# First loop: the normalising work moves to GpSimd, ScalarE weighs the first state into PSUM and makes three copies

## The chip, the cores and the metric

One core of a Trainium2 chip runs the whole kernel in one launch. The metric is the device time of that core in microseconds, lower is better. Five engines work side by side, each in the order of its own instruction queue: TensorE (PE, its weight loads PEld), VectorE (DVE), ScalarE (ACT), GpSimd (POOL) and SyncE (SP), which only issues transfers here. They wait for each other by semaphores alone.

## What is computed

Six layers act on x (128 batches of 32 rows, 256 wide) with a context of 257 rows for each batch. The first loop, the only one that the change touches, holds the first two layers and the keys of the fourth:

```python
x = x + _L0_xattn_ref(ctx_1024, _layernorm(x), wq, wk, wv)        # softmax attention over 257 rows
x = x + _L0_attn_ref(_layernorm(x), W_in, b_in, W_gate, ...)      # selective scan, 16 states
# inside the scan:  h = h*exp(A*d_t) + (x_t*d_t)*B_mat ;  y_t = h @ c0 ;  out = gate*(y + x*D) @ W_out.T
# in the fourth layer, from the context alone:
k = relu(ctx @ Wk + bk) + EPS ;  k = k / sp
k = k**3 / norm(k**3) * norm(k)                                   # for each row
kv = einsum('bhjc,bhjd->bhcd', k, v) ;  ks = k.sum(axis=2)
```

## The kernel before

The first loop is a software pipeline of 37 steps. In step G the attention of block A = G (four batches, 128 rows) runs beside the end of the keys of block C = G − 1, the scan of J = G − 4 and the rest of the scan of Z = G − 5. A scan unit J is one of four 128-channel blocks of a group of four blocks, 512 columns wide, so the 32 units are 8 groups times 4. From step 4 to step 31 all parts run together. Every engine has one function for a step (`pe_step`, `dve_step`, `act_step`, `pool_step`) that writes its instructions in a fixed order by hand, so nothing overtakes anything on an engine.

The scan of a unit: ScalarE makes the decays of 16 states (L761), VectorE runs the recurrences (L1024, two states in a call of `dve_scan`), and the states are weighed and summed in three ways. Pairs 1 to 5 are weighed in place by ScalarE (`act_weigh`, L770) and added up by GpSimd in `yac` (`pool_add`, L928 and L931, then `pool_join`, L936). Pairs 6 and 7 are weighed by VectorE into the PSUM bank `ps_y` (L1046, L1043). Pair 0 starts that bank: TensorE multiplies its first state with a diagonal matrix of weights (`pe_states`, L640; the diagonals are built once by `dve_diagonals`), and VectorE adds its second (L1031). VectorE then adds `yac` to the sum (L1142, behind the join) and multiplies by the gate (L1153). On TensorE every fourth step also holds the output projection of a group (L661, two parts, which VectorE adds at L1063), and the step before it the query projection of the next group (L556).

The keys of a block: TensorE projects them (L582), VectorE clamps them into `kcube` (L1056, `dve_keys`), ScalarE squares them with row sums (L783), GpSimd cubes them (L921, `pool_cube`), ScalarE squares the cubes for the other sum (L790), GpSimd makes the ratio of the two norms (L911 and L915, `pool_ratio`, once for a pair of batches), ScalarE multiplies the rows in place (L801, `act_normalise`, four instructions for a pair), and TensorE makes the products with the context (L594, `pe_gram`) and the sums of the keys (L620). Those sums are copied by VectorE to `kse` (L1193) for TensorE to transpose (L630).

The attention of a block: scores (L570), softmax by ScalarE (L831), the transposed probabilities copied by VectorE to `pT` (L1106), the product (L710), the result transposed again and copied by VectorE to `oT` (L1149), the value projection (L730), the new x (L1164). Then comes the layer norm of the next layer: VectorE's statistics (L1170 to L1177, semaphore `x_var`), GpSimd's reciprocal root and shift (L964 to L967, semaphore `nbias_ready`), and ScalarE's `lnh` (L899), which TensorE transposes in the next step (L682).

GpSimd's order in a step is: the fourth sum of the last unit (L931), the ratio of the second key pair (L911), cube 0, the fifth sum, the join (L936), cube 1, the ratio of the first key pair, the first sum (L928), xb (L958), L964 to L967, the second sum, cube 2, L983, the third sum, cube 3.

Of the kernel before, what the change touches and what calls it, by code (L numbers as in the profile page):

```python
# [11 lines left out]
ALU = mybir.AluOpType  # L12
# [22 lines left out]
BY_PE = tuple(q for q in range(NPAIR) if q not in BY_POOL and q not in BY_DVE)  # L35
NPE = len(BY_PE)
# [88 lines left out]
def big_home(v, k):  # L125
# [11 lines left out]
    ("rinv_ready", NG), ("y_state", NACC * NG), ("scan_done", NST * NG), ("decay_ready", NST * NG), ("y_full", NPE * NG))  # L137
# [3 lines left out]
def loop1_tiles(sb):  # L141
# [42 lines left out]
    diag = sb("diag", [P, CB, P])  # L184
# [31 lines left out]
def prologue1(nc, a, v, sem):  # L216
    (ident, isp, nhalf, roots, ones, kv_all, ks_all, m_qk, wv, w_k, wv1, w_pT, w_oT, kbias, ones_b, epi, bout, cols, a_neg,
     w_st, d_vec, b_x, b_gh, db_x, left_n, pairmask, diag, abuf, gL, gP, yg, qT, delta, dx) = (v[k] for k in (
        "ident isp nhalf roots ones kv_all ks_all m_qk wv w_k wv1 w_pT w_oT kbias ones_b epi bout cols a_neg "
        "w_st d_vec b_x b_gh db_x left_n pairmask diag abuf gL gP yg qT delta dx").split())  # L220
# [16 lines left out]
    v["in_mask"], v["in_w"], v["s_left"], v["s_diag"] = in_mask, in_w, s_left, sem("pro_diag")  # L237
# [211 lines left out]
def main1(nc, a, v, prep):  # L449
    (ident, ones, nhalf, roots, kv_all, ks_all, cx, cT, m_qk, wv, w_k, wv1, w_pT, w_oT, kbias, ones_b, epi, bout, a_neg, w_st, d_vec,  # L450
     b_x, b_dl, b_gh, db_x, left_n, pairmask, diag, kcube, ksq, junk, s26, rat, rk, Gs, kvt, kse, xcur, xT, qT, bst, mv0, mv1,
# [3 lines left out]
            "b_x b_dl b_gh db_x left_n pairmask diag kcube ksq junk s26 rat rk Gs kvt kse xcur xT qT bst mv0 mv1 "  # L455
# [103 lines left out]
    def pe_scores(pe, G):  # L559
        pe.wait_ge(S["cT_in"][G % 2], 16 * (G // 2 + 1))  # L560
        if G % SG == 0:
            pe.wait_ge(S["pj_act"], act_took("q", 2 * (G // SG) + 1))
        if G >= 2:
            pe.wait_ge(S["kse_ready"], G - 1)
        if G:
            pe.wait_ge(S["p_ready"], G)
        for dc in range(DC):
            for b in range(GB):
                t0 = (G % SG * GB + b) * T
                last = pe.matmul(ps_s[b * T:(b + 1) * T, 0:L], qT[:, dc, t0:t0 + T], cT[G % 2][:, b, dc, :],  # L570
                                 start=(dc == 0), stop=(dc == DC - 1), skip_group_check=True)
        last.then_inc(S["s_full"], 1)
# [25 lines left out]
    def pe_finish(pe, G):  # L598
        pe.wait_ge(S["gs_ready"], GB * (G + 1))
        if G:  # L600
            pe.wait_ge(S["kvt_ready"], G)
        fin = ps_f[:, 0:D].rearrange("p (b c e) -> p b c e", b=GB, c=DC)
        for half in range(2):
            for dc in range(DC):
                for r in range(4):
                    f0 = half * P + r * T
                    last = pe.matmul(fin[r * T:(r + 1) * T, :, half, :], wv1[:, dc, f0:f0 + T],
                                     Gs[:, dc, :, f0:f0 + T], start=(dc == 0), stop=(dc == DC - 1),
                                     skip_group_check=True)
        last.then_inc(S["fin_full"], 1)  # L610
# [21 lines left out]

    def pe_states(pe, J, q):
        k = BY_PE.index(q)
        if k == 0 and J == 0:
            pe.wait_ge(v["s_diag"], CB)
        pe.wait_ge(S["scan_done"], NST * J + 2 * q + 1)
        if J:
            pe.wait_ge(S["y_read"], J)
        pe.matmul(ps_y[:, :], diag[:, J % CB, :], pe_home(J, q)[:, 0, :], start=True, stop=True).then_inc(S["y_full"], 1)  # L640
# [23 lines left out]
    def pe_step(pe, G):  # L664
# [19 lines left out]
        A, C, J, Z, g, sc = at(G - 1)  # L684
        if J is not None:
            pe_states(pe, J, 0)
        A, C, J, Z, g, sc = at(G)
# [60 lines left out]
    def pe_home(J, q):  # L748
        return gL[0]

# [4 lines left out]
    def act_decay(act, J, q):  # L755
        if q == 0:
            act.wait_ge(S["pj_act"], act_took("delta", J))
        for i in range(2):
            if q >= 2 or J:
# [3 lines left out]
                           scale=a_neg[:, J % CB, 2 * q + i:2 * q + i + 1]).then_inc(S["decay_ready"], 1)  # L763

# [28 lines left out]
    def act_normalise(act, G, pair):  # L793
        k = 2 * G + pair
        act.wait_ge(S["rk_ready"], k + 1)
        act.wait_ge(S["s6_ready"], 2 * (k + 1))
        for i in range(2):
            N = G * GB + 2 * pair + i
            t = kcube[N % RING]
            for j in range(2):  # L800
                last = act.activation(t[:, j, :], t[:, j, :], ACT.Copy, scale=rk[k % 2][:, 2 * i + j:2 * i + j + 1])  # L801
            last.then_inc(S["kn_ready"], 1)

    def act_gram(act, G, b):
        N = G * GB + b
        act.wait_ge(S["g_full"], N + 1)
        if G and b == 0:
            act.wait_ge(S["fin_full"], G)
        act.activation(Gs[:, :, b, :], b3(ps_g, DC), ACT.Copy).then_inc(S["gs_ready"], 1)  # L809

# [6 lines left out]
    def act_step(act, G):  # L817
# [31 lines left out]
        if C is not None:  # L849
            act_gram(act, C, 1)  # L850
            act_normalise(act, C, 1)
# [42 lines left out]
        if A is not None:  # L894
            act_gram(act, A, 0)
            act.wait_ge(S["nbias_ready"], A + 1)
            if A:
                act.wait_ge(S["hT_full"], A)
            act.activation(lnh[:, :], xcur[A % 2][:, :], ACT.Identity, bias=nbias[:, 0:1],  # L899
                           scale=rstd1[:, 0:1]).then_inc(S["lnh_ready"], 1)  # L900
# [6 lines left out]
    def pool_ratio(pool, G, pair):  # L907
# [7 lines left out]
        pool.tensor_tensor(rk[p][:, :], rat[p][:, 0:4], rat[p][:, 4:8], ALU.mult).then_inc(S["rk_ready"], 1)  # L915

# [21 lines left out]
    def pool_step(pool, G):  # L938
# [3 lines left out]
        if C is not None:  # L942
            pool_ratio(pool, C, 1)
        if A is not None:
# [15 lines left out]
        if A is not None:  # L960
# [6 lines left out]
            pool.tensor_tensor(nbias[:, :], nbias[:, :], rstd1[:, :], ALU.mult).then_inc(S["nbias_ready"], 1)  # L967
        if J is not None:
# [28 lines left out]
    def dve_scan(dve, J, q):  # L997
# [7 lines left out]
        elif q in BY_PE:  # L1005
            k = BY_PE.index(q)
            dst = pe_home(J, q)
# [18 lines left out]
    def dve_weigh_first(dve, Z):  # L1026

        n = 2 * BY_PE[0] + 1
        dve.wait_ge(S["y_full"], Z + 1)
        dve.wait_ge(S["scan_done"], NST * Z + n + 1)  # L1030
        dve.scalar_tensor_tensor(out=ps_y[:, :], in0=pe_home(Z, BY_PE[0])[:, 1, :], scalar=w_st[:, Z % CB, n:n + 1], in1=ps_y[:, :],  # L1031
# [33 lines left out]
    def dve_step(dve, G):  # L1065
# [36 lines left out]
        if A is not None:  # L1102
            dve.wait_ge(S["pT_full"], A + 1)
            if A:
                dve.wait_ge(S["pv_full"], A)
            dve.tensor_copy(pT[:, :], ps_m[:, 0:2 * P]).then_inc(S["pT_ready"], 1)  # L1106
# [38 lines left out]
        if A is not None:  # L1145
            dve.wait_ge(S["oT_full"], A + 1)
            if A:
                dve.wait_ge(S["o_full"], A)
            dve.tensor_copy(oT[:, :, :], b3(ps_m[:, 0:D], DC)).then_inc(S["oT_ready"], 1)  # L1149
# [36 lines left out]
        if C is not None:  # L1186
# [4 lines left out]
            if C:  # L1191
                dve.wait_ge(S["kst_full"], C)
            dve.tensor_copy(kse[:, :], ps_f[:, D:2 * D]).then_inc(S["kse_ready"], 1)  # L1193
# [8 lines left out]

    def dve_diagonals(dve):
        n = 2 * BY_PE[0]
        for cb in range(CB):
            dve.tensor_scalar(diag[:, cb, :], ident[:, :], w_st[:, cb, n:n + 1], None, ALU.mult).then_inc(v["s_diag"], 1)

    with nc.Block() as block:
# [43 lines left out]
        def _(dve):  # L1252
            dve_stats0(dve, 0)
            dve.wait_ge(v["in_mask"], 32)
            for G in range(-1, STEPS + 1):
# [7 lines left out]
                if G == 2:  # L1263
                    dve_diagonals(dve)
# [934 lines left out]
```

## Time and profile before

| | before |
|---|---|
| runs, us | 1789.62, 1793.94, 1785.12 (median 1789.62) |
| span of the profiled execution, us | 1792.2 |
| instructions in it | 41870 |
| busy, us | PE 1626.6, DVE 1510.3, ACT 1498.2, POOL 1204.1 |
| first loop | up to about 1100 us of the span |

The span is that of one execution, so sums are made against 1792.2 us and compared with the median by their difference. Idle time of an engine costs nothing unless it is the one that the end waits for, so the loop is read step by step: which engine has no idle time in a step, and which waits end last in it. A step is counted from one start of L1120 on VectorE (once a step) to the next.

### The profile page before, as it was taken

What the parts mean: (1) busy time and instruction counts of PE and PEld (TensorE: products, weight loads), DVE (VectorE), ACT (ScalarE), POOL (GpSimd) and SP (SyncE); (2) the same over time, 40 slices, a digit from 0 to 9 for tenths busy, and PEclk for the clock granted to TensorE, in tenths of its full rate; (3) what the DMA queues carried; (4) which work ended last, traced back from release to release, by engine and by line L of the source; (5) the groups of instructions that cost most, each with busy time, mean ns of one, the idle gap of its engine ahead of it and who ended that gap; (6) DMA issues with size and microseconds to landing.
All of it is one profiled execution on the core that took longest, in us unless ns stands there. A gap on an engine that the chain in (4) does not pass through costs nothing. (4 is left out here: it accounts for less than half of the span.)

```text
span 1792.2 us, 41870 instructions
## 1 busy us (share of the span) xinstructions
PE 1626.6 (91%) x13936; PEld 1117.8 (62%) x13967; DVE 1510.3 (84%) x2798; ACT 1498.2 (84%) x3471; POOL 1204.1 (67%) x1430
## 2 busy tenths in 40 slices
PE   7999999999999999999999853779999999999974
PEld 4666566565665666566565521557777777777752
DVE  5439999999999999999999999556888888888853
ACT  4569999999999999999999968136888888888864
POOL 2537767677676776767767654177888888878752
PEclk9999999999999999999999966898999999999976
DMA  9413122122231321223122130000000000000000
GB/s 261 133 63 118 54 85 99 54 101 83 72 111 54 107 77 60 100 77 107 54 68 81 48 117 0 15 12 8 17 18 12 17 15 15 15 15 15 12 7 13
DMA packets 54227, 107.11 MB, mean 60 GB/s; under 512 B 8401, under 2 KB 30929, under 8 KB 49233
## 3 DMA queue, kind: packets, MB, share of 16 engines
q1 hardware_dynamic: 54096, 105.51, 18.0%
q8 instruction: 66, 1.08, 0.2%
q14 instruction: 65, 0.52, 0.1%
HBM read 96.97 MB, written 8.52 MB: 59 GB/s over the span
## 5 line engine op out<-in xcount | busy, mean ns | idle before, releaser
L761 ACT ACTIVATE abuf<-delta,cols 128x496 f32<-128x496 f32 x512 | 331.2, 705 | 4.1 <-DVE yac L1024 3.0
L931 POOL TENSOR_TENSOR yac<-yac,gP 128x1024 f32<-128x1024 f32 x128 | 302.8, 2365 | 33.3 <-ACT gP L770 31.7
L1024 DVE TENSOR_TENSOR_SCAN gP<-abuf,ps_s 128x512 f32<-128x512 f32 x256 | 296.3, 1201 | 0.4 <-POOL yac L931 0.4
L582 PE MATMUL ps_kv<-w_k,cT 128*128 128x256 f32 x1024 | 255.4, 392 | 0.0
L594 PE MATMUL ps_kv<-kcube,cx 128*128 128x256 f32 x1024 | 249.3, 386 | 0.6 <-ACT kcube L801 0.5
L651 PE MATMUL ps_kv<-hT,w_pT 128*128 128x512 f32 x384 | 190.9, 621 | 45.3 <-ACT delta L846 35.9
L921 POOL TENSOR_TENSOR kcube<-kcube,ksq 128x512 f32<-128x512 f32 x128 | 166.1, 1298 | 93.7 <-ACT ksq L783 93.7
L594 PEld LDWEIGHTS ps_kv<-kcube,cx 128*128 128x128 f32 x1024 | 190.5, 191 | 58.9 <-issue 28.7
L582 PEld LDWEIGHTS ps_kv<-w_k,cT 128*128 128x128 f32 x1024 | 184.1, 190 | 49.1 <-issue 29.2
L770 ACT ACTIVATE gP<-gP,cols 128x512 f32<-128x512 f32 x256 | 170.2, 717 | 0.0
L911 POOL TENSOR_TENSOR rat<-s,roots 128x8 f32<-128x8 f32 x64 | 105.9, 1655 | 93.8 <-ACT junk L790 93.8
L1024 DVE TENSOR_TENSOR_SCAN gL<-abuf,ps_s 128x512 f32<-128x512 f32 x128 | 148.7, 1203 | 1.7 <-ACT abuf L761 1.6
L651 PEld LDWEIGHTS ps_kv<-hT,w_pT 128*128 128x128 f32 x384 | 70.4, 196 | 113.9 <-issue 49.8
L1599 PE MATMUL ps_t<-pjT,gT 128*128 128x256 f32 x512 | 119.5, 387 | 0.0
L801 ACT ACTIVATE kcube<-kcube,rk 128x256 f32<-128x256 f32 x256 | 109.2, 508 | 4.1 <-POOL rk L915 4.1
L1599 PEld LDWEIGHTS ps_t<-pjT,gT 128*128 128x128 f32 x512 | 95.7, 191 | 24.2 <-issue 11.9
L783 ACT ACTIVATE ksq<-kcube 128x256 f32<-128x256 f32 x256 | 103.5, 409 | 8.2 <-DVE kcube L1056 8.2
L790 ACT ACTIVATE junk<-kcube 128x256 bf16<-128x256 f32 x256 | 103.9, 411 | 4.6 <-POOL kcube L921 4.6
L1056 DVE TENSOR_TENSOR kcube<-ps_kv,epi 128x512 f32<-128x512 f32 x128 | 87.2, 681 | 24.1 <-PE ps_kv L582 24.1
L809 ACT ACTIVATE Gs<-ps_kv 128x512 f32<-128x512 f32 x128 | 75.3, 588 | 22.4 <-PE ps_kv L594 22.4
L1939 DVE TENSOR_TENSOR kTm<-kTe,mask 128x1024 f32<-128x1024 f32 x32 | 50.4, 1574 | 29.8 <-ACT kTe L1769 29.8
L1024 DVE TENSOR_TENSOR_SCAN gV<-abuf,ps_s 128x512 f32<-128x512 f32 x64 | 74.4, 1204 | 0.3
(327 smaller groups left out, 4056.0 us busy)
## 6 DMA issues: line engine op xcount, KB each, us to landing
cT<-in_h_ctxT SPq DMA_DIRECT2D x32, 1028.0 KB, 7.4
cx<-in_ctx SPq DMA_DIRECT2D x32, 1024.0 KB, 5.4
xT<-in_h_xT SPq DMA_DIRECT2D x8, 512.0 KB, 3.7
xcur<-in_x SPq DMA_DIRECT2D x32, 128.0 KB, 2.1
left_n<-in_ctx SPq DMA_DIRECT2D x128, 32.0 KB, 1.9
x_mid<-xb SPq DMA_DIRECT2D x16, 256.0 KB, 2.4
x_c<-x_mid SPq DMA_DIRECT2D x32, 128.0 KB, 2.0
out<-y SPq DMA_DIRECT2D x32, 128.0 KB, 1.7
```

The costliest lines, as they stand in the source:

```text
L582: last = pe.matmul(bank[:, j * D:(j + 1) * D], cT[G % 2][:, b, dc, j * P:(j + 1) * P], w_k[:, dc, :], start=False, stop=(dc == DC - 1), sk ...
L594: last = pe.matmul(ps_g[:, dc * D:(dc + 1) * D], cx[G % 2][:, b, j, dc * P:(dc + 1) * P], kcube[N % RING][:, j, :], start=(j == 0), stop=( ...
L651: last = pe.matmul(ps_p, w_pT[:, dc, r * P:(r + 1) * P], hT[s % 2][:, dc, :], start=(dc == 0), stop=(dc == DC - 1))
L761: act.activation(abuf[q % 2][:, i, :].rearrange("p (b t) -> p b t", t=T)[:, :, 1:T], delta[J % 2][:, :].rearrange("p (b t) -> p b t", t=T) ...
L770: last = act.activation(t[:, i, :], t[:, i, :], ACT.Copy, scale=w_st[:, J % CB, 2 * q + i:2 * q + i + 1])
L790: last = act.activation(junk[:, j, :], kcube[N % RING][:, j, :], ACT.Square, accum_out=s26[p][:, 4 + 2 * k + j:5 + 2 * k + j])
L801: last = act.activation(t[:, j, :], t[:, j, :], ACT.Copy, scale=rk[k % 2][:, 2 * i + j:2 * i + j + 1])
L911: pool.tensor_tensor(rat[p][:, :], s26[p][:, :], roots[:, :], ALU.pow).then_inc(S["rat_ready"], 1)
L921: pool.tensor_tensor(t[:, :, :], t[:, :, :], ksq[:, :, :], ALU.mult).then_inc(S["k3_ready"], 1)
L931: pool.tensor_tensor(yac[:, :, :], yac[:, :, :], pool_home(q)[:, :, :], ALU.add).then_inc(S["pacc_done"], 1)
L1024: dve.tensor_tensor_scan(dst[:, i, :], abuf[q % 2][:, i, :], ps_u[:, :], 0.0, ALU.mult, ALU.add).then_inc(S["scan_done"], 1)
L1599: last = pe.matmul(ps_c1[:, 0:D], gT[:, f, :], W["pjT"][:, f, :], start=(f == 0), stop=(f == FC - 1))
```

## The change

Eight edits, all in the first loop:

- The first state of pair 0 is weighed by ScalarE straight into `ps_y` (`act_first_state`, behind the decays of pair 3), instead of by TensorE's product with the diagonal. The diagonals go away.
- The keys are normalised by GpSimd (`pool_normalise`, each behind its ratio) instead of ScalarE.
- `lnh` is made by GpSimd, right behind `nbias`, instead of ScalarE.
- The copies to `pT`, `oT` and `kse` are made by ScalarE (`act_probabilities`, `act_attended`, `act_key_sums`) instead of VectorE.
- TensorE waits for `kvt_ready` ahead of the scores and for `kse_ready` ahead of `pe_finish`, as the two halves of that PSUM bank are now read by two engines.

```diff
 def pe_scores(pe, G):
         if G >= 2:
             pe.wait_ge(S["kse_ready"], G - 1)
+            pe.wait_ge(S["kvt_ready"], G - 1)
 def pe_finish(pe, G):
         pe.wait_ge(S["gs_ready"], GB * (G + 1))
+        pe.wait_ge(S["kse_ready"], G + 1)
-    def pe_states(pe, J, q):
...
-        pe.matmul(ps_y[:, :], diag[:, J % CB, :], pe_home(J, q)[:, 0, :], start=True, stop=True).then_inc(S["y_full"], 1)
+    def act_first_state(act, J):
+        n = 2 * FIRST
+        act.wait_ge(S["scan_done"], NST * J + n + 1)
+        if J:
+            act.wait_ge(S["y_read"], J)
+        act.activation(ps_y[:, :], gL[0][:, 0, :], ACT.Copy, scale=w_st[:, J % CB, n:n + 1]).then_inc(S["y_full"], 1)
-    def act_normalise(act, G, pair):
...
-                last = act.activation(t[:, j, :], t[:, j, :], ACT.Copy, scale=rk[k % 2][:, 2 * i + j:2 * i + j + 1])
+    def act_probabilities(act, A):
...
+        act.activation(pT[:, :], ps_m[:, 0:2 * P], ACT.Copy).then_inc(S["pT_ready"], 1)
+    def act_attended(act, A):
...
+        act.activation(oT[:, :, :], b3(ps_m[:, 0:D], DC), ACT.Copy).then_inc(S["oT_ready"], 1)
+    def act_key_sums(act, C):
...
+        act.activation(kse[:, :], ps_f[:, D:2 * D], ACT.Copy).then_inc(S["kse_ready"], 1)
 def act_step(act, G):
             act_gram(act, C, 1)
-            act_normalise(act, C, 1)
+        if A is not None:
+            act_probabilities(act, A)
...
             act_decay(act, J, 2)
+        if A is not None:
+            act_attended(act, A)
...
             act_decay(act, J, 3)
+            act_first_state(act, J)
             act_weigh(act, J, 1)
         if C is not None:
             act_gram(act, C, 3)
-        if A is not None:
-            act_normalise(act, A, 0)
+            act_key_sums(act, C)
...
-            act.activation(lnh[:, :], xcur[A % 2][:, :], ACT.Identity, bias=nbias[:, 0:1],
-                           scale=rstd1[:, 0:1]).then_inc(S["lnh_ready"], 1)
+    def pool_normalise(pool, G, pair):
+        k = 2 * G + pair
+        pool.wait_ge(S["rk_ready"], k + 1)
+        pool.wait_ge(S["s6_ready"], 2 * (k + 1))
+        for i in range(2):
+            N = G * GB + 2 * pair + i
+            t = kcube[N % RING]
+            for j in range(2):
+                last = pool.tensor_scalar(t[:, j, :], t[:, j, :], rk[k % 2][:, 2 * i + j:2 * i + j + 1], 1.0, ALU.mult, ALU.mult)
+            last.then_inc(S["kn_ready"], 1)
 def pool_step(pool, G):
             pool_ratio(pool, C, 1)
+            pool_normalise(pool, C, 1)
...
             pool_ratio(pool, A, 0)
+            pool_normalise(pool, A, 0)
...
             pool.tensor_tensor(nbias[:, :], nbias[:, :], rstd1[:, :], ALU.mult).then_inc(S["nbias_ready"], 1)
+            pool.wait_ge(S["nbias_ready"], A + 1)
+            if A:
+                pool.wait_ge(S["hT_full"], A)
+            pool.tensor_scalar(lnh[:, :], xcur[A % 2][:, :], rstd1[:, 0:1], nbias[:, 0:1], ALU.mult, ALU.add).then_inc(S["lnh_ready"], 1)
 def dve_step(dve, G):
-            dve.tensor_copy(pT[:, :], ps_m[:, 0:2 * P]).then_inc(S["pT_ready"], 1)
...
-            dve.tensor_copy(oT[:, :, :], b3(ps_m[:, 0:D], DC)).then_inc(S["oT_ready"], 1)
...
-            dve.tensor_copy(kse[:, :], ps_f[:, D:2 * D]).then_inc(S["kse_ready"], 1)
```

## Rows read from the trace of the kernel before

**Rows 1.** The page: busy time, share of the span and instructions of each engine.

```profile
PE 1626.6 (91%) x13936; PEld 1117.8 (62%) x13967; DVE 1510.3 (84%) x2798; ACT 1498.2 (84%) x3471; POOL 1204.1 (67%) x1430
```

**Rows 2.** Four steps: stretch, length, busy us (instructions) by engine, PEclk, DMA, GB/s.

```profile
506.19:541.65 35.46, 35.46 (x215) 24.51 (x207) 31.84 (x50) 31.94 (x82) 24.28 (x21) 1.00 0.29 97
541.65:572.46 30.81, 29.20 (x175) 18.11 (x176) 30.22 (x48) 29.98 (x75) 21.74 (x19) 1.00 0.22 78
572.46:603.32 30.86, 29.16 (x175) 18.02 (x176) 30.27 (x49) 30.31 (x78) 22.55 (x20) 1.00 0.22 77
603.32:634.71 31.39, 31.39 (x182) 19.59 (x181) 30.31 (x48) 31.07 (x79) 22.27 (x20) 1.00 0.23 77
```

**Rows 3.** Waits of GpSimd, step from 541.65: total us, times, longest.

```profile
POOL kcube L921 <- ACT ksq L783: 3.1, 1, 3.1
POOL rat L911 <- ACT junk L790: 3.0, 1, 3.0
POOL nbias L964 <- DVE ve L1177: 2.0, 1, 2.0
POOL yac L928 <- ACT yac L770: 0.4, 1, 0.4
```

**Rows 4.** Timeline of VectorE, plain step: start us, length us, engine, line, operation.

```profile
543.61 0.68 DVE L1142 TENSOR_TENSOR yg<-yg,yac 128x512 f32<-128x512 f32 x1
...
546.45 0.40 DVE L1149 COPY oT<-ps_m 128x256 f32<-128x256 f32 x1
546.77 0.68 DVE L1153 SCALAR_TENSOR_TENSOR yg<-gate,yg 128x512 f32<-128x512 f32 x1
...
574.42 0.69 DVE L1142 TENSOR_TENSOR yg<-yg,yac 128x512 f32<-128x512 f32 x1
```

**Rows 5.** Timeline of GpSimd, the same step and the start of the next.

```profile
556.00 0.23 POOL L964 TENSOR_TENSOR nbias<-mv,nhalf 128x1 f32<-128x1 f32 x1 [2.03 <-DVE ve L1177]
...
569.08 1.28 POOL L921 TENSOR_TENSOR kcube<-kcube,ksq 128x512 f32<-128x512 f32 x1
...
572.76 1.27 POOL L936 TENSOR_TENSOR yac<-yac 128x512 f32<-128x512 f32 x1
```

**Rows 6.** Timeline of TensorE around the product with the diagonal.

```profile
561.18 1.02 PE L640 MATMUL ps_t<-gL,diag 128*128 128x512 f32 x2
562.04 1.89 PE L594 MATMUL ps_kv<-kcube,cx 128*128 128x256 f32 x8
```

**Rows 7.** Timeline of ScalarE: a copy out of PSUM, and four normalising instructions.

```profile
538.30 0.58 ACT L809 ACTIVATE Gs<-ps_kv 128x512 f32<-128x512 f32 x1
538.78 1.70 ACT L801 ACTIVATE kcube<-kcube,rk 128x256 f32<-128x256 f32 x4
```

**Rows 8.** GpSimd's operations of 128x256: duration ns min/median/max, first and last start.

```profile
L1836 POOL COPY x4b<-x x32: 397/398/400, 1201.9 to 1751.3; 128x256 f32<-128x256 f32 x32
L958 POOL TENSOR_TENSOR xb<-xcur,bout x32: 724/734/746, 54.6 to 1028.9; 128x256 f32<-128x256 f32 x32
```

**Rows 9.** Waits of VectorE in the long step.

```profile
DVE kvt L1190 <- PE ps_c L607: 2.1, 1, 2.1
DVE xb L1063 <- PE ps_kv L661: 1.0, 1, 1.0
```

**Rows 10.** Durations of two lines (as rows 8), and L1136 beside the join.

```profile
L1136 DVE SCALAR_TENSOR_TENSOR kv_all<-kvt,pairmask,kv_all x32: 343/347/1130, 75.4 to 1046.4; 128x128 f32<-128x128 f32 x32
L921 POOL TENSOR_TENSOR kcube<-kcube,ksq x128: 1264/1274/4020, 29.1 to 1009.9; 128x512 f32<-128x512 f32 x128
507.89 0.64 DVE L1136 SCALAR_TENSOR_TENSOR kv_all<-kvt,pairmask,kv_all 128x128 f32<-128x128 f32 x1
```

**Rows 11.** Timeline of ScalarE and of GpSimd, from L790 to cube 1.

```profile
506.42 0.43 ACT L790 ACTIVATE junk<-kcube 128x256 bf16<-128x256 f32 x1
507.10 1.27 POOL L936 TENSOR_TENSOR yac<-yac 128x512 f32<-128x512 f32 x1
510.09 1.28 POOL L921 TENSOR_TENSOR kcube<-kcube,ksq 128x512 f32<-128x512 f32 x1 [1.71 <-ACT ksq L783]
```

More of the change, by code:

```diff
@@ L34 @@
 BY_DVE = (6, 7)
-BY_PE = tuple(q for q in range(NPAIR) if q not in BY_POOL and q not in BY_DVE)
-NPE = len(BY_PE)
+FIRST = 0
 NADD = len(BY_POOL)
@@ L631, in pe_sums @@
         last.then_inc(S["kst_full"], 1)
-    def pe_states(pe, J, q):
[L634 to L639, printed above, removed]
-        pe.matmul(ps_y[:, :], diag[:, J % CB, :], pe_home(J, q)[:, 0, :], start=True, stop=True).then_inc(S["y_full"], 1)
     def pe_project(pe, kind, J):
@@ L683, in pe_step @@
             last.then_inc(S["hT_full"], 1)
[L684 to L687, printed above, removed]
         if C is not None:
@@ L791, in act_square @@
             last.then_inc(S["s6_ready"], 1)
-    def act_normalise(act, G, pair):
[L794 to L800, printed above, removed]
-                last = act.activation(t[:, j, :], t[:, j, :], ACT.Copy, scale=rk[k % 2][:, 2 * i + j:2 * i + j + 1])
-            last.then_inc(S["kn_ready"], 1)
     def act_gram(act, G, b):
@@ L809, in act_gram @@
         act.activation(Gs[:, :, b, :], b3(ps_g, DC), ACT.Copy).then_inc(S["gs_ready"], 1)
+    def act_probabilities(act, A):
+        act.wait_ge(S["pT_full"], A + 1)
+        if A:
+            act.wait_ge(S["pv_full"], A)
+        act.activation(pT[:, :], ps_m[:, 0:2 * P], ACT.Copy).then_inc(S["pT_ready"], 1)
+    def act_attended(act, A):
+        act.wait_ge(S["oT_full"], A + 1)
+        if A:
+            act.wait_ge(S["o_full"], A)
+        act.activation(oT[:, :, :], b3(ps_m[:, 0:D], DC), ACT.Copy).then_inc(S["oT_ready"], 1)
+    def act_key_sums(act, C):
+        act.wait_ge(S["kse_full"], C + 1)
+        if C:
+            act.wait_ge(S["kst_full"], C)
+        act.activation(kse[:, :], ps_f[:, D:2 * D], ACT.Copy).then_inc(S["kse_ready"], 1)
     def act_query(act, s, ec):
@@ L868, in act_step @@
             act_decay(act, J, 2)
+        if A is not None:
+            act_attended(act, A)
+        if J is not None:
             act.wait_ge(S["pj_full"], filled("gate", J))
@@ L1004, in dve_scan @@
                 dve.wait_ge(S["y_read"], J)
-        elif q in BY_PE:
-            k = BY_PE.index(q)
-            dst = pe_home(J, q)
+        elif q == FIRST:
+            dst = gL[0]
             if J:
@@ L1026, in dve_weigh_first @@
     def dve_weigh_first(dve, Z):
-        n = 2 * BY_PE[0] + 1
+        n = 2 * FIRST + 1
         dve.wait_ge(S["y_full"], Z + 1)
         dve.wait_ge(S["scan_done"], NST * Z + n + 1)
-        dve.scalar_tensor_tensor(out=ps_y[:, :], in0=pe_home(Z, BY_PE[0])[:, 1, :], scalar=w_st[:, Z % CB, n:n + 1], in1=ps_y[:, :],
+        dve.scalar_tensor_tensor(out=ps_y[:, :], in0=gL[0][:, 1, :], scalar=w_st[:, Z % CB, n:n + 1], in1=ps_y[:, :],
                                  op0=ALU.mult, op1=ALU.add).then_inc(S["y_state"], 1)
@@ L1144, in dve_step @@
             dve_scan(dve, J, 0)
[L1145 to L1148, printed above, removed]
-            dve.tensor_copy(oT[:, :, :], b3(ps_m[:, 0:D], DC)).then_inc(S["oT_ready"], 1)
         if Z is not None:
@@ L1201, in dve_step @@
             dve_keys(dve, A, 3)
[L1203 to L1206, printed above, removed]
     with nc.Block() as block:
```

26 lines of the change are left out of this document (7 added, 19 removed).

## The prediction, made before the change was timed

> **What bounds the kernel now.** I read the page first: over the whole span TensorE, VectorE and ScalarE are all busy for most of the time, GpSimd for 67% [rows 1]. That says nothing of who decides, so I cut the first loop into its steps, from one start of L1120 to the next. Four steps are one period: 35.46, 30.81, 30.86 and 31.39 us, 128.5 us together [rows 2]. The reader is to see who has no idle time in each. In the long step, which also holds the output projection, and in the last, which holds the query projection, TensorE is busy for all of it (35.46 of 35.46, 31.39 of 31.39). In the two plain steps TensorE has about 1.7 us to spare, and VectorE is busy for 30.22 of 30.81 us: VectorE sets them. ScalarE is close behind it (29.98 and 30.31 us), and GpSimd is busy for about 22 us. By these shares the change looks sound: it takes work off the three full engines and gives it to the one with 8 to 9 us to spare.
>
> So the question is where that spare time lies. GpSimd's waits in a plain step are 3.1 us for L783, 3.0 us for L790, 2.0 us for L1177 and 0.4 us for L770, 8.5 us in all [rows 3]. In the order of its queue (pool_step) all four stand between the end of `pool_join` and the start of L964: before the second cube, before the second ratio, before `pool_add(J, 1)` and before L964. From L964 on, through the end of the step and the first third of the next, to the end of the join, it has no wait worth a row. That is one half of a ring that closes once in a step, and it is the view on which I build:
>
> - VectorE: from L1142, which waits for the join, through scans 0 to 3 to L1177, which releases L964: 543.61 to 556.00, so 12.39 us [rows 4, 5].
> - GpSimd: from L964 at 556.00 to the end of the join at 572.76 + 1.27 = 574.03: 18.03 us [rows 5].
> - VectorE's next L1142 starts at 574.42 [rows 4]. The join had been done for 0.39 us.
>
> The ring is thus 12.39 + 18.03, and some 0.05 us for the release of L1142 (an estimate): 30.47 us in a step of 30.81. GpSimd, idle for over a quarter of the step, is 0.34 us short of setting it.
>
> **The change, part by part.**
>
> *TensorE* loses the product with the diagonal, L640: it starts at 561.18 and the next line at 562.04, 0.86 us a step [rows 6]. It is worth that in the two steps that TensorE fills, and nothing elsewhere.
>
> *VectorE* loses three copies out of PSUM. That of oT takes 546.45 to 546.77, 0.32 us from start to start [rows 4]; the other two have the same shape, so 0.95 us a step. Its column in a plain step falls from 30.81 to 29.86. The building of the diagonals, four small instructions in one early step, I cost at nothing.
>
> *ScalarE* loses eight normalising instructions, four of which take 1.70 us (L801), and the one for lnh. It gains three copies of 128x256 out of PSUM, each at most L809's 0.58 us, which is twice as wide, and one 128x512 pass into PSUM, which no row shows; the nearest is L809, the same width out of PSUM, so I take 0.6 and twice that as the upper bound [rows 7]. Against the 3.4 us of normalising alone it is at least 0.5 us lighter, and it was not the bound. Its waits for `first_state` and the copies are for work done long before at those places (the scan half a step ahead, transposes of the line before), so I cost them at nothing; behind them in its queue stand the decays, and one that came late would cost VectorE its next scan.
>
> *GpSimd* gains nine one-input instructions of 128x256: eight to normalise, one for lnh. None of this kind is in the trace. Bounds: a copy of that shape takes 0.40 us (L1836), a two-input operation 0.73 us (L958) [rows 8]. I take 0.50: it reads one tensor as the copy does, and has two multiplications and a column of scalars besides. Nine are 4.5 us, which is less than the 8.5 us of waits. But what counts is the place:
>
> - `pool_normalise(A, 0)`, four of them, stands behind the second ratio and ahead of `pool_add(J, 1)`. After it come 0.4 and 2.0 us of waits, so its 2.0 us are hidden but for little.
> - lnh stands behind L967, inside the ring, and waits for its own engine's nbias first (some 0.1 us, an estimate).
> - `pool_normalise(C, 1)`, four of them, stands behind the ratio (L911, L915) and ahead of the cube at 569.08, inside the ring [rows 5]. Behind it are queued the cube (for which ScalarE waits before it makes dx), the last sum and the join, for which VectorE waits at L1142.
>
> So five of nine lengthen the ring: 30.47 − 0.32 (the copy of oT lay on its VectorE half; the other two copies did not) + 0.1 + 5 × 0.50 = 32.7 us. At the copy's price it is 32.2, at that of a two-input operation 33.9. VectorE's own 29.86 us are then no longer the bound, and the 0.95 us saved there turn into a wait before L1142.
>
> The steps: the two plain ones go from 30.8 to 32.7 (+1.9 each), that with the queries from 31.4 to 32.7 (+1.3). The long one gains: VectorE lost 2.1 us in it before L1190 and 1.0 us before L1063 to TensorE [rows 9], and a VectorE that comes later through the ring meets a TensorE which is no longer behind. Its bounds are the ring alone, 32.7, and TensorE's chain as it was less L640, 35.46 − 0.86 = 34.6. I take 33.1: VectorE's 31.84 us of work less 0.95, and 2.2 us of waits left. Four steps are then 3 × 32.7 + 33.1 = 131.2 against 128.5: +2.7. This period runs six times (steps 8 to 31): +16. Steps 4 to 7 have no output projection and so no gain: 3 × 1.9 + 1.3 = +7. Before and behind these the scan and the attention don't run together, and I take no difference. Sum: +23 us. The profiled execution spans 1792.2 us, the median of the runs is 1789.6; added to the median this is 1813 us.
>
> *Where VectorE and GpSimd meet.* L1136, which reads two tensors from SBUF, takes 0.35 us in the median and 1.13 at most; it takes 0.64 us at 507.89, where the join of GpSimd (507.10 to 508.37) was still running, and ends 0.16 us behind it. A cube on GpSimd, L921, has taken 4.02 us instead of 1.27 [rows 10, 11]. In the old order L1142 always ran while GpSimd waited for L783. When the ring binds, GpSimd goes from the join straight to the next cube, and L1142, which reads two SBUF tensors and starts at the same moment, can stand behind it for about 1 us: by L1136's row it would end some 0.15 us plus its own 0.3 after the cube. Both are counted from the first cube of the step. ScalarE, freed by it, needs 510.09 − 506.42 = 3.67 us from L790 to the next cube's release [rows 11]; GpSimd's sum and join end 574.03 − (569.08 + 1.28) = 3.67 us after it [rows 5]. I cannot tell which is first. If it is the cube, 1.0 us is added to every step. The Trainium skill, SBUF — State Buffer, section "Who interferes with whom", has this as a rule: a VectorE instruction with two SBUF inputs contends with a GpSimd instruction that reads SBUF, and whichever starts first holds the shared pair for its whole length. The two lines agree with it [rows 10].
>
> The Trainium skill, GPSIMD Engine Reference, section 3.1, puts a GpSimd loop with up to two arithmetic operations per element at 1.03 cycles per element; as an estimate by that page the new instruction costs what the copy does, and the sum would be that of the bound at 0.40.
>
> **The rivals.**
>
> A. *The ring*, as above: 1813 us. From the bounds of the price, 1802 (0.40: +1.2 six times, +5) to 1844 (0.73: 33.9 in all steps, +7.1 six times, +11).
>
> B. *The ring, and L1142 behind the cube in every step*: 33.7 in all four, 134.8 against 128.5, six times +6.3 and +11 for steps 4 to 7: 1838 us. For it: what L1136 and L921 show [rows 10]. Against it: the tie in the start, and that a late ScalarE gives the port to L1142.
>
> C. *Ring at the copy's price, and the long step gives most of it back*: 32.2 in all four steps, 128.8, no more than +0.3 six times and +5: 1796 us.
>
> D. *The shares are right and the new work is hidden*, faster: VectorE sets the plain steps with 29.86, TensorE the others with 30.53 and 34.6; 124.9 against 128.5, −3.6 six times and −3.7: 1764 us. Its place is the stretch of GpSimd from L964 to the join. It decides if five new instructions there cost less than 0.34 + 0.32 − 0.1 us together for the step to stay at 30.8, so 0.11 us each; the cheapest GpSimd row of this shape is 0.40. What speaks for it is that I read the ring from one step and could have taken a wait for ScalarE in it for GpSimd's own time. That the change doesn't do what it says I rule out: each moved instruction is in the diff.
>
> **How the numbers follow.** A 0.55, B 0.18, C 0.15, D 0.12. The time is A's. The range reaches down to C and up past B: 1794 to 1844; D stays outside. About 0.5% (9 us) is what a measurement of this kernel can tell from no change: slower by more in A and B, 0.73; within it in C, 0.15; faster in D, 0.12.
>
> **What would show it.** Right: plain steps of 32 to 33 us from L1120 to L1120; a wait of VectorE before L1142 for L936, about 2.8 us in each plain step, which is not there now; GpSimd without a wait from L964 to the join; no wait before L630 any more; the long step shorter than 35.46. L1142 longer than 0.7 us shows B. Wrong: GpSimd's new instructions under 0.4 us or over 0.73; plain steps at or below 30.8; waits of VectorE before the scans (then ScalarE's new order decides, which I cost at nothing).

## The result, and the profile after

| | before | after |
|---|---|---|
| runs, us | median 1789.2 (1785.1 to 1793.9) | median 1843.3 (1838.3 to 1848.1) |
| ratio of the times | | 1.0304, 95% interval 1.0275 to 1.0332 |
| span of the profiled execution, us | 1792.2 | 1836.4 |

The change makes the kernel 3.0% slower, 54 us by the medians, where 23 us (1.3%) were forecast: the right way and inside the range, but with more than double the forecast loss. The busy row of the page after, which answers to [rows 1]:

```profile
PE 1609.7 (88%) x13872; PEld 1111.5 (61%) x13903; DVE 1525.3 (83%) x2698; ACT 1430.0 (78%) x3311; POOL 1337.6 (73%) x1718
```

GpSimd has 133 us more, as it should. But VectorE, which lost about a hundred copies of 0.4 us, has 15 us *more* busy time. Two instructions of its own have become longer: L1152 (L1142 before) and L1146 (L1136 before), which stands ahead of it; their rows are below. Four steps, cut at L1130 (L1120 before), answer to [rows 2]:

```profile
525.54:561.29 35.75, 35.75 (x223) 24.92 (x223) 30.62 (x45) 29.23 (x74) 28.72 (x29) 1.00 0.30 97
561.29:591.71 30.42, 28.00 (x159) 17.75 (x161) 29.35 (x46) 27.47 (x68) 24.10 (x28) 0.94 0.23 79
591.71:625.68 33.97, 29.73 (x176) 18.46 (x178) 31.42 (x43) 28.49 (x72) 27.00 (x29) 0.95 0.19 71
625.68:658.87 33.19, 31.03 (x184) 19.40 (x187) 31.27 (x44) 29.46 (x74) 26.22 (x29) 1.00 0.22 72
```

This period is 133.3 us instead of 128.5; the six periods differ, from 133.3 to 136.0 us, with a mean of 134.7. In the third and fourth step no engine is busy all the time: a ring of waits sets them, not a full engine. The ring in the timeline, first VectorE, then GpSimd, in a step of 33.83 us (it answers to [rows 4, 5]):

```profile
461.14 1.71 DVE L1152 TENSOR_TENSOR yg<-yg,yac 128x512 f32<-128x512 f32 x1 [1.31 <-POOL yac L945]
...
473.99 0.15 DVE L1182 TENSOR_SCALAR ve<-mv 128x1 f32<-128x1 f32 x1
```

```profile
459.76 1.28 POOL L945 TENSOR_TENSOR yac<-yac 128x512 f32<-128x512 f32 x1
461.04 1.27 POOL L930 TENSOR_TENSOR kcube<-kcube,ksq 128x512 f32<-128x512 f32 x1
...
474.23 0.23 POOL L975 TENSOR_TENSOR nbias<-mv,nhalf 128x1 f32<-128x1 f32 x1 [0.79 <-DVE ve L1182]
...
475.34 0.55 POOL L982 TENSOR_SCALAR lnh<-xcur,rstd,nbias 128x256 f32<-128x256 f32 x1
475.85 2.36 POOL L940 TENSOR_TENSOR yac<-yac,gP 128x1024 f32<-128x1024 f32 x1
...
488.09 1.84 POOL L923 TENSOR_SCALAR kcube<-kcube,rk 128x256 f32<-128x256 f32 x4
489.89 1.28 POOL L930 TENSOR_TENSOR kcube<-kcube,ksq 128x512 f32<-128x512 f32 x1
```

Read it so: VectorE waits for the join (L945), from L1152 to L975 it is 474.23 − 461.14 = 13.09 us, and from L975 to the end of the next join, a step of 33.83 us after 459.76 + 1.28 = 461.04, it is 494.87 − 474.23 = 20.64 us. The next cube of GpSimd starts at 461.04, L1152 at 461.14: the cube comes 0.1 us first, and L1152 takes 1.71 us instead of 0.69. VectorE's wait before it is 1.31 us, not the 2.8 that the prediction named, because L1146 beside GpSimd's sum (L940, 457.32 to 459.69) runs from 457.91 to 459.83, 1.92 us instead of 0.35, and fills the rest. The waits of GpSimd in this step answer to [rows 3]:

```profile
POOL rat L909 <- ACT junk L782: 5.3, 1, 5.3
POOL nbias L975 <- DVE ve L1182: 0.8, 1, 0.8
POOL yac L940 <- ACT gP L762: 0.2, 1, 0.2
```

GpSimd still waits 6 us in a step that it sets, all but 0.2 of it outside the stretch from L975 to the join. Prices of the new instructions, and all L1152 and L1146 (durations min/median/max in ns), as [rows 8, 10]:

```profile
L923 POOL TENSOR_SCALAR kcube<-kcube,rk x256: 474/478/483, 34.8 to 1061.8; 128x256 f32<-128x256 f32 x128
L982 POOL TENSOR_SCALAR lnh<-xcur,rstd,nbias x32: 548/549/552, 37.7 to 1047.7; 128x256 f32<-128x256 f32 x32
L1152 DVE TENSOR_TENSOR yg<-yg,yac x32: 682/1696/1728, 158.1 to 1170.4; 128x512 f32<-128x512 f32 x32
L1146 DVE SCALAR_TENSOR_TENSOR kv_all<-kvt,pairmask,kv_all x32: 343/1336/1943, 72.9 to 1092.0; 128x128 f32<-128x128 f32 x32
```

L1130, at which the steps are cut, is not on the ring: in the step from 456.21 VectorE comes to L1152 with some 3 us in hand (L1146's 1.57 us too many and the wait of 1.31), so L1130 can be late by that much and cost nothing. The ring itself is counted from one start of L1152 to the next, here called a turn. Five starts in a row, from VectorE's timeline:

```profile
563.25 0.68 DVE L1152 TENSOR_TENSOR yg<-yg,yac 128x512 f32<-128x512 f32 x1
...
596.07 1.71 DVE L1152 TENSOR_TENSOR yg<-yg,yac 128x512 f32<-128x512 f32 x1 [1.32 <-POOL yac L945]
...
629.89 1.69 DVE L1152 TENSOR_TENSOR yg<-yg,yac 128x512 f32<-128x512 f32 x1 [1.32 <-POOL yac L945]
...
663.72 1.71 DVE L1152 TENSOR_TENSOR yg<-yg,yac 128x512 f32<-128x512 f32 x1 [1.31 <-POOL yac L945]
...
697.56 0.69 DVE L1152 TENSOR_TENSOR yg<-yg,yac 128x512 f32<-128x512 f32 x1
```

The turns are 32.82, 33.82, 33.83 and 33.84 us: 33.8 behind a long L1152, 1.0 less behind a short one, although the steps between them, cut at L1130, are anything from 30.42 to 35.93 us. In the six periods L1152 is long in 14 of 24 steps (all third and fourth steps and two of the long ones) and takes 1.37 us in one more; with steps 5 to 7, where it is long too, that is 18 us in all.

### The profile page after: what moved, and what is told of

It reads as the page before. It is cut to its first block and busy times, and to the rows that moved or that the text cites. A ratio compares the mean times of both kernels' runs of the same rounds, so it can differ in the third digit from the quotient of the medians.

```text
span 1836.4 us, 41825 instructions
## 1 busy us (share of the span) xinstructions
PE 1609.7 (88%) x13872; PEld 1111.5 (61%) x13903; DVE 1525.3 (83%) x2698; ACT 1430.0 (78%) x3311; POOL 1337.6 (73%) x1718
## 5 line engine op out<-in xcount | busy, mean ns | idle before, releaser
L745 ACT ACTIVATE abuf<-delta,cols 128x496 f32<-128x496 f32 x512 | 334.4, 701 | 36.4 <-DVE gL L1038 33.4
L940 POOL TENSOR_TENSOR yac<-yac,gP 128x1024 f32<-128x1024 f32 x128 | 302.2, 2361 | 21.0 <-ACT gP L762 19.8
L581 PE MATMUL ps_kv<-w_k,cT 128*128 128x256 f32 x1024 | 264.9, 403 | 0.0
L642 PE MATMUL ps_kv<-hT,w_pT 128*128 128x512 f32 x384 | 203.2, 655 | 61.4 <-ACT delta L845 31.3
L581 PEld LDWEIGHTS ps_kv<-w_k,cT 128*128 128x128 f32 x1024 | 189.6, 195 | 51.4 <-issue 29.4
L930 POOL TENSOR_TENSOR kcube<-kcube,ksq 128x512 f32<-128x512 f32 x128 | 167.2, 1306 | 33.2 <-ACT ksq L775 33.1
L642 PEld LDWEIGHTS ps_kv<-hT,w_pT 128*128 128x128 f32 x384 | 74.9, 208 | 136.0 <-issue 54.8
L923 POOL TENSOR_SCALAR kcube<-kcube,rk 128x256 f32<-128x256 f32 x256 | 117.6, 478 | 6.3
L790 ACT ACTIVATE Gs<-ps_kv 128x512 f32<-128x512 f32 x128 | 74.6, 583 | 21.1 <-PE ps_kv L593 21.1
L1813 POOL TENSOR_TENSOR kTm<-kTe,mask 128x1024 f32<-128x1024 f32 x32 | 64.2, 2006 | 15.5 <-ACT kTe L1764 15.5
```

Of the source, the lines that this page charges most:

```text
L581: last = pe.matmul(bank[:, j * D:(j + 1) * D], cT[G % 2][:, b, dc, j * P:(j + 1) * P], w_k[:, dc, :], start=False, stop=(dc == DC - 1), sk ...
L642: last = pe.matmul(ps_p, w_pT[:, dc, r * P:(r + 1) * P], hT[s % 2][:, dc, :], start=(dc == 0), stop=(dc == DC - 1))
L745: act.activation(abuf[q % 2][:, i, :].rearrange("p (b t) -> p b t", t=T)[:, :, 1:T], delta[J % 2][:, :].rearrange("p (b t) -> p b t", t=T) ...
L923: last = pool.tensor_scalar(t[:, j, :], t[:, j, :], rk[k % 2][:, 2 * i + j:2 * i + j + 1], 1.0, ALU.mult, ALU.mult)
L930: pool.tensor_tensor(t[:, :, :], t[:, :, :], ksq[:, :, :], ALU.mult).then_inc(S["k3_ready"], 1)
L940: pool.tensor_tensor(yac[:, :, :], yac[:, :, :], pool_home(q)[:, :, :], ALU.add).then_inc(S["pacc_done"], 1)
```

## The experiments

The theory: a ring through VectorE and GpSimd sets the steps; five of the nine new instructions lengthen it, and L1152, which stands behind GpSimd's cube, adds a microsecond. Rivals: another wait (ScalarE's new order) sets the step; any work on GpSimd costs, wherever it stands; the copies or the first state on ScalarE cost something. In the first four runs one thing of the changed kernel is taken back or put right in each. All ratios are against the kernel before.

**x_order: the cube held until VectorE has read yac**

```diff
         if A is not None:
+            if Z is not None:
+                pool.wait_ge(S["y_summed"], Z + 1)
             pool_cube(pool, A, 1)
```

> The changed kernel with one wait more: GpSimd starts the second cube of a step (L930) only when VectorE has added yac to yg (L1152). Nothing else is changed. Theory (a ring through GpSimd, lengthened by L1152 standing behind that cube): L1152 falls from 1.71 us to 0.68 in the steps where it is long, the plain steps from 33.8 to 32.8 us, some 2 to 3 us in each period of four steps, about -18 us in all: 1825 us. The cube itself starts 0.6 us later, which costs nothing, as GpSimd waits 5.25 us for ScalarE behind it. Rival 1 (the two meet there, but another wait, of ScalarE in its new order, sets the step): same time as the changed kernel, 1843 us. Rival 2 (the delayed cube delays ScalarE's squares and the ratio): slower, 1850 us or more.

Measured: 1828.1 us, 1.0209 (1.0181 to 1.0236), 15 us less than the changed kernel. L1152 is short, in VectorE's timeline:

```profile
591.39 0.69 DVE L1154 TENSOR_TENSOR yg<-yg,yac 128x512 f32<-128x512 f32 x1 [1.32 <-POOL yac L945]
```

and the third step of the period falls from 33.97 to 32.28 us. So adding a wait makes the kernel faster, and the collision is part of the ring. The fourth step, cut at L1130, however, grew to 34.56 us:

```profile
587.00:619.28 32.28, 28.33 (x176) 17.88 (x180) 30.37 (x44) 28.51 (x72) 26.37 (x29) 1.00 0.21 74
619.28:653.84 34.56, 32.55 (x184) 19.80 (x180) 31.13 (x46) 30.14 (x77) 28.64 (x30) 0.95 0.20 70
```

Its granted clock is 0.95; the last section comes back to that. On the ring it did not grow: the turns from 591.39 are 32.83 and 32.92 us, and only the one behind them, which holds most of the long step, is 34.40.

**x_lnh_act: lnh on ScalarE again**

```diff
-            pool.tensor_scalar(lnh[:, :], xcur[A % 2][:, :], rstd1[:, 0:1], nbias[:, 0:1], ALU.mult, ALU.add).then_inc(S["lnh_ready"], 1)
...
+            act.activation(lnh[:, :], xcur[A % 2][:, :], ACT.Identity, bias=nbias[:, 0:1], scale=rstd1[:, 0:1]).then_inc(S["lnh_ready"], 1)
```

> The changed kernel with lnh made by ScalarE again, at its old place; the rest of the change stays. Ring theory: the ring loses 0.52 us for the instruction and 0.15 us for its wait, so 0.66 us in each of the three steps in four that it sets: about -2 us in a period, -13 us in all, 1830 us. ScalarE has 5.3 us of idle time in these steps, so its 0.5 us more cost nothing. Rival (ScalarE's queue or the copies decide): same time or slower, 1843 us or more.

Measured: 1821.4 us, 1.0175 (1.0154 to 1.0195), −22 us. The steps that were 33.83 are 33.15 to 33.17: −0.67, as expected from the ring to 0.01 us. The expectation counted that in three steps of four; the turns fall by 0.67 us in all four (32.13, 33.16, 33.17 and 33.16 from 553.67 on), and 27 of them from step 5 to step 32 make 18 us, which is what the profiled executions differ by (1836.4 and 1818.8 us); the 4 us more of the medians stay open. From step 7 to step 27 every fourth step is 33.2 us with a granted clock of 1.00.

**x_n1_act and x_n0_act: four instructions back to ScalarE, from inside and from outside the ring**

```diff
 # x_n1_act                                      # x_n0_act
-            pool_normalise(pool, C, 1)
+            act_normalise(act, C, 1)     # behind act_gram(act, C, 1), ahead of act_probabilities
...
-            pool_normalise(pool, A, 0)
+            act_normalise(act, A, 0)     # behind act_key_sums(act, C)
```

> The changed kernel with the second key pair (pool_normalise(C, 1), inside the ring) normalised by ScalarE again at its old place, while the first pair stays on GpSimd. Ring theory: the ring loses four times 0.45 us and 0.15 us, 1.95 us, so 31.9 us in the steps that were 33.8; the long step near 35.5 and the one behind it at 30.4 stay: about 129.5 us in a period against 133.8, some -35 us in all, 1805 us. Rival (all that GpSimd was given counts alike, wherever it stands): 1.8 us in each of 28 steps, -50 us, 1793 us, and the same again for the first pair.

> The changed kernel with the first key pair (pool_normalise(A, 0), outside the ring, ahead of GpSimd's waits) normalised by ScalarE again at its old place, while the second pair stays on GpSimd. It moves as many instructions back as the other run does. Ring theory: these four are hidden on GpSimd, and hidden on ScalarE: within 6 us of the changed kernel, 1843 us. Rival (all that GpSimd was given counts alike): -50 us, 1793 us.

Measured: 1823.7 us, 1.0181 (1.0158 to 1.0204), for the four inside the ring, and 1844.6 us, 1.0300 (1.0273 to 1.0327), for the four outside. The same number of the same instruction is worth 20 us at the one place and nothing at the other. That rules out that GpSimd's load as such costs. But 20 us are not the expected 38. VectorE waited no longer for the join. TensorE's waits in the third step:

```profile
PE ps_m L685 <- ACT pr L841: 1.8, 1, 1.8
PE ps_m L697 <- ACT pT L807: 1.6, 1, 1.6
```

That for pr is in the changed kernel too (1.79 us at 619.39); that for pT is new. I had put the four instructions ahead of the copy to pT on ScalarE, which the change itself had brought there.

**x_n1_late: the same, with the copy to pT first**

```diff
             act_gram(act, C, 1)
-            act_normalise(act, C, 1)
         if A is not None:
             act_probabilities(act, A)
+        if C is not None:
+            act_normalise(act, C, 1)
```

> As the run that gave the second key pair back to ScalarE, but with the copy to pT ahead of the four normalising instructions on ScalarE instead of behind them. In that run VectorE no longer waited for the join, yet TensorE waited 1.3 to 1.6 us for pT (L697) and ScalarE's squares for the cube. Theory (the missing 15 us were the copy to pT standing 1.7 us later in ScalarE's queue): no wait for pT, plain steps near 31.0, the long step near 35.4, 1800 us or less. Rival (ScalarE, now at some 30 us of work in a step, or TensorE's part of the long step holds it): within 5 us of that run, 1823 us.

Measured: 1796.2 us, 1.0039 (1.0022 to 1.0057): 27 us less by the order of two entries in a queue. L697 waits no more, and the plain step is 31.04 us, where the ring without the four and without a collision gives 30.9.

**x_five_act: all five instructions of the ring on ScalarE, the four outside it on GpSimd**

The edits of x_n1_late and x_lnh_act together.

> The changed kernel with the five instructions that stand inside the ring (the second key pair and lnh) on ScalarE again, the copy to pT ahead of them; the first key pair stays on GpSimd, where its place is outside the ring, and the copies and the first state stay on ScalarE. Ring theory: the ring is back at 30.3 us; VectorE has 29.9, ScalarE some 30.3 us in a plain step, TensorE 30.5 in the step with the queries and 34.6 to 35.4 in the long one: about 126.5 us in a period against 128.5 before the change, -14 us against before: 1776 us. Rival (the copies or the first state on ScalarE cost a wait of their own): no faster than before, 1790 us or more.

Measured: 1785.5 us, 0.9984 (0.9975 to 0.9993), the only version that is faster than before by more than its interval, by 3 us of the 14 that I expected. The four steps:

```profile
498.84:534.30 35.46, 35.46 (x223) 24.74 (x212) 31.35 (x47) 32.25 (x84) 26.83 (x25) 1.00 0.29 98
534.30:564.14 29.84, 27.38 (x171) 17.18 (x169) 29.25 (x46) 28.90 (x72) 22.48 (x23) 1.00 0.23 80
564.14:594.53 30.39, 28.14 (x176) 17.75 (x172) 29.80 (x46) 30.27 (x78) 24.46 (x24) 1.00 0.22 79
594.53:625.91 31.38, 30.55 (x176) 19.27 (x176) 29.89 (x46) 30.96 (x79) 24.22 (x24) 1.00 0.21 77
```

The plain steps fell as far as ScalarE allows (30.27 of 30.39). The other two did not: 35.46 and 31.38, as before, although TensorE has 0.86 us less to do. In the fourth step it now waits 0.83 us for hT from ScalarE, which is busy for 30.96 of the 31.38 us. That it carries this delay into the long step, where it is busy throughout, is my reading; no run tests it.

**x_nine_act: all nine on ScalarE, nothing on GpSimd**

x_five_act, and x_n0_act's edit.

> All nine instructions back on ScalarE; of the change only the first state and the three copies on ScalarE are left, so nothing is added to GpSimd. Ring theory: ScalarE then has some 31.9 us of work in a plain step and sets it: 31.9, 31.9, 32.3 and about 35.4, 131.5 us in a period, 1808 us. Rival (any work off GpSimd is good, GpSimd alone is what made the change slow): 1776 us or less, as fast as the run with five of them.

Measured: 1816.7 us, 1.0157 (1.0140 to 1.0173). The plain step is 31.76 us and ScalarE is busy for all of it:

```profile
578.15:609.91 31.76, 28.17 (x176) 17.75 (x172) 30.52 (x45) 31.76 (x83) 22.71 (x20) 1.00 0.21 75
```

That is 9 us more than expected; in three of the six periods the fourth step takes 34.4 to 34.5 us instead of 32.8, with a granted clock of 0.95. So the copies and the first state need room on ScalarE, and four instructions on GpSimd make it: the idea was sound for the four outside the ring.

**x_lnh_order: the two prices together**

x_lnh_act, and x_order's wait.

> lnh on ScalarE again and the second cube held until VectorE has read yac. If the two prices are separate and add up, the steps at 33.16 us with lnh on ScalarE fall by 1.03 to 32.1, the long one stays at 35.4, the one behind it at 30.0: about 129.6 us in a period against 131.6, 1808 us. Rival (both shorten the same slack, so that the second gives little): 1818 us or more.

Measured: 1803.2 us, 1.0081 (1.0065 to 1.0097). The steps are

```profile
576.96:609.10 32.14, 28.20 (x176) 17.83 (x172) 30.25 (x45) 28.98 (x73) 26.32 (x28) 1.00 0.22 75
609.10:641.23 32.13, 30.83 (x181) 19.40 (x180) 30.24 (x45) 29.92 (x75) 26.30 (x28) 1.00 0.23 75
```

33.83 − 0.66 − 1.03 = 32.14: the two prices add up.

**b_n0_pool and b_n1_pool: one part of the change alone, in the kernel before**

```diff
 # b_n0_pool: outside the ring                   # b_n1_pool: inside it
-            act_normalise(act, A, 0)
+            pool_normalise(pool, A, 0)     # behind pool_ratio(pool, A, 0)
...
-            act_normalise(act, C, 1)
+            pool_normalise(pool, C, 1)     # behind pool_ratio(pool, C, 1)
```

> The kernel before, with one part of the change alone: the first key pair normalised by GpSimd (pool_normalise(A, 0), outside the ring), nothing else moved. Ring theory: hidden in GpSimd's waits, and the 1.6 us that ScalarE saves were not the bound (VectorE 30.8, TensorE 31.4 and 35.5): within 5 us of before, 1788 us. Rival (work on GpSimd costs wherever it stands): 1.8 us in each of 28 steps, +50 us, 1838 us.

> The kernel before, with the second key pair alone normalised by GpSimd (pool_normalise(C, 1), inside the ring). Ring theory: the ring goes from 30.47 by 1.81 and 0.15 to 32.4 us, and L1142, which then waits for the join, stands behind the next cube for another 1.0: 33.4 us in three steps of four, the one behind the long step at 30.8: about 133 us in a period against 128.5, 1824 us; without that collision 1808 us. Rival (the same number of instructions as in the other run, so the same result): 1788 us if they are hidden, 1838 us if they are not.

Measured: 1788.0 us, 0.9996 (0.9983 to 1.0009), for the first, and 1812.6 us, 1.0133 (1.0112 to 1.0153), for the second. The plain steps of the second are 32.48 us, the ring's 32.4, but L1153 (L1142 before) is not long in them, only in the long steps (1.7 us); so the time lies between the 1808 and the 1824 us that the expectation gave without and with the collision. VectorE and GpSimd side by side, in two timelines:

```profile
583.92 0.69 DVE L1153 TENSOR_TENSOR yg<-yg,yac 128x512 f32<-128x512 f32 x1 [1.32 <-POOL yac L946]
```

```profile
582.54 1.28 POOL L946 TENSOR_TENSOR yac<-yac 128x512 f32<-128x512 f32 x1
583.96 1.79 POOL L931 TENSOR_TENSOR kcube<-kcube,ksq 128x512 f32<-128x512 f32 x1
```

Here VectorE starts 0.04 us ahead of the cube, and it is the cube that takes 0.5 us longer. In the changed kernel the cube was 0.1 us ahead, and VectorE took 1.0 us longer. The collision goes to whoever is later by some hundredths of a microsecond.

**x_copies_dve: the copies on VectorE again**

pT, oT and kse are copied at the places and with the waits of the kernel before; all else as in the changed kernel.

> The changed kernel with the three copies (pT, oT, kse) on VectorE again. Ring theory: only that to oT lies on the ring, so 0.32 us more in each step that the ring sets, +1 us in a period, +6 us in all: 1849 us, although VectorE has 0.95 us more work in a step and ScalarE as much less. Rival (the copies on ScalarE cost a wait of their own, which is gone): faster than the changed kernel, 1835 us.

Measured: 1847.7 us, 1.0335 (1.0315 to 1.0355). The third step is 34.17 us, 0.34 more than 33.83: of 0.95 us of copies only the one on the ring counts.

**x_five_kse: an attempt to even ScalarE and VectorE**

x_five_act, with the copy to kse on VectorE at its old place.

> The fastest version so far (the five instructions inside the ring on ScalarE again) with the copy to kse on VectorE again. In that version ScalarE had 0.12 us of idle time in the plain steps of 30.39 us and VectorE 0.59. Moving 0.27 us from ScalarE to VectorE evens them: plain steps 30.2 us, the long step unchanged at 35.47, some 3 us less in all: 1783 us. Rival (TensorE's wait for kse behind VectorE's transpose comes back): 1786 us or more.

Measured: 1789.3 us, 0.9999 (0.9985 to 1.0012): no gain, as the rival had it. The four steps in the profile are 127.04 us together against 127.07, and TensorE waits for kse again, 0.9 us in the four steps.

## Why the prediction was right or wrong

**Right: that a ring sets the steps, and its length.** GpSimd's half was forecast as 18.03 + 0.1 + 5 × 0.50 = 20.63 us and is 20.64. The price was 0.45 us from start to start for normalising (1.81 for four) and 0.51 for lnh (475.34 to 475.85), 2.32 us instead of 2.5; waits in front of them, which I took as 0.1, are 0.3. That the two errors cancel is luck. The price lies between the bounds but nearer the copy's: 0.478 and 0.549 us in the medians against 0.40, so the estimate that put it at the copy's own was low. That the four instructions outside the ring are hidden was right twice over (x_n0_act, b_n0_pool), and so was that the copy to oT alone lies on it (x_copies_dve).

**Wrong: the choice between A and B.** The step that failed is the collision of L1152 (L1142 before) with the cube, which the forecast sum put at nothing. I saw the tie at the end of the join, wrote that I could not tell who is first, and yet gave 0.55 to the case in which VectorE is never late, against 0.18. The cube is first by 0.1 us, L1152 takes 1.71 us, and VectorE's half is 13.09 us instead of 12.39 − 0.32 = 12.07. The ring is 33.8 us, B's 33.7. In the changed kernel this adds 1.0 us to 14 of 24 steps, not to all as B had it: in the step behind the long one, and in half of the long ones, L1152 is short. Behind the long step the cube comes later, as GpSimd waits for ScalarE's squares (1.04 us before 429.27, 2.16 before 564.96), and L1152 is ahead of it. With steps 5 to 7 the collision is 18 us of what is missing, 31 us by the medians and 21 by the profiled executions. By holding the cube x_order took 15 of them off; one turn in four, that of the long step, stays at 34.1 to 34.4 us there. The upper end of the range, 1844 us, stood for a price of 0.73 us for each instruction; that the measured time lies just under it has another cause, the collision. The Trainium skill, SBUF — State Buffer, section "Who interferes with whom", says that it is the order of issue that decides who blocks. The traces agree, with 0.1 us one way in the changed kernel and 0.04 us the other way in b_n1_pool.

**Wrong in the split, right in the sum only as the steps are cut: the long step.** I gave it 33.1 us and the step behind it 32.7. It is 35.75 and the other 30.42: 66.2 together against 65.8. The long step keeps its length because TensorE still fills it, and L1130 then comes late against the ring, which makes the step behind it short. On the ring the split is gone: the two turns are 33.83 and 33.84 us where the clock stays at 1.00 in the step ahead of the long one (from 629.89 on), and 33.88 and 34.41 where it falls (from 494.96 on). That is 67.7 or 68.3 us instead of 65.8, so the sum of the two steps came out by luck.

**Missed, but small on the ring: TensorE's clock.** See the last section: the fourth step takes 35.5 us in three of the six periods instead of 33.2 to 33.4. Cut at L1130, four of the six periods have 2.6, 1.0, 2.7 and 2.2 us more than 133.3, but most of that is L1130 coming late. Two turns together are 68.3 and 68.4 us where the clock falls in steps 15 and 27, and 67.6 to 67.7 in the three periods where the fourth step keeps it, so on the ring a fall goes with 0.6 to 0.7 us.

**Small misses.** Step 31 was 28.8 us before, as it already runs without a next block, and is 35.5 now; I had counted it as a full step, which hides 3 us. The start of the loop came 2.5 us earlier in the profile (the first L1130 at 122.7, L1120 at 125.2) and I had taken no difference there. The profiled executions differ by 44 us and the medians by 54; the difference between the two is not explained by anything that I ran. The four executions of the changed kernel roughly follow their mean granted clock, 0.951 at 1838 us (the profiled one), 0.949 and 0.947 at 1843, 0.945 at 1848, but only one was traced.

**What of the change was good.** By these runs the loss lies in the five instructions on GpSimd between L975 and the join, with what they bring about, the collision first. x_five_act keeps the rest and is 3 us faster than before; the plain steps gain, but TensorE waits for ScalarE's full queue in the step ahead of the long one. That TensorE's 0.86 us would come off the steps that it fills did not come true in x_five_act, and in no run did a version gain by it what I had expected.

## What to carry to other kernels

Before work goes to an engine with spare time, find where in its queue the spare time lies and which ring of waits runs through the rest: the same four instructions were free in one place and cost 24 us in another. A slack of 0.3 us in such a ring leaves no room for five instructions of 0.5 us, whatever the shares of busy time say. Count the ring from start to start of an instruction that lies on it; one that has slack against the ring, as L1130 here, moves from step to step and shows gains and losses that are none. Where two engines that can block each other are released by the same instruction, treat the collision as the likely case, and order them by a wait if it matters.

## What was not expected of the hardware

In the changed kernel TensorE's granted clock falls inside the loop, where it was 1.00 all along in the four steps of [rows 2]. Stretches of the step from 490.04 to 525.54 (TensorE alone: stretch, length, busy time, clock, DMA, GB/s), and two of its instruction groups:

```profile
490.04:517.75 27.71, 25.04 (x162) 1.00 0.25 86
517.75:523.62 5.87, 5.87 (x15) 0.71 0.01 3
523.62:530.00 6.38, 6.38 (x48) 1.00 0.00 1
```

```profile
517.75 2.78 PE L642 MATMUL ps_kv<-hT,w_pT 128*128 128x512 f32 x4 [2.44 <-ACT hT L823]
...
523.62 1.88 PE L642 MATMUL ps_kv<-hT,w_pT 128*128 128x512 f32 x4
```

TensorE had waited 2.44 us for hT, which ScalarE makes late because it waits for GpSimd's cubes; behind that wait the clock is 0.71 in the mean for 5.9 us, between the two levels of 1.2 and 2.4 GHz, and the same four products take 2.78 us instead of 1.88. VectorE then waits 1.2 us for the keys, and the step, cut at L1130, is 35.5 us. Most of that delay ends in VectorE's slack before L1152: the turn over it is 33.88 us, and the next 34.41. In x_order the same wait was 2.00 us, and L642 behind it took 3.26 us:

```profile
645.99 3.26 PE L642 MATMUL ps_kv<-hT,w_pT 128*128 128x512 f32 x4 [2.00 <-ACT hT L823]
```

In the step from 625.68 to 658.87 of the changed kernel TensorE waited 2.16 us at this place and kept its clock, so the length of this one wait does not decide it; what does was not tried. The clocks of 0.94 and 0.95 in the second and third step shown first come from another place: behind waits of 1.79 us for pr the clock is 0.71 from 585.00 to 590.00, and 0.77 and then 0.68 from 619.40 to 625.68. Nor does the length of the ring decide alone: from step 5 to step 30 every step has 1.00 in x_lnh_order and x_five_act, but in x_n1_late, with plain steps of 31.0 us, five have 0.94 or 0.95. What goes with a fall on the ring differs too: 0.6 to 0.7 us in the changed kernel, but 1.6 us in x_nine_act, where ScalarE is busy all the time (two turns of 69.1 us from 480.41, with 0.95, against 67.5 from 612.88, with 1.00). So where the clock falls, a ring that leaves TensorE waiting can be paid for twice; in the changed kernel the second payment was small.
